# Linear attention with feature-major numerators in 64-column tiles, and denominators in a tile of their own

## The chip, the cores and the metric

One core of one Trainium2 chip runs the whole program. The metric is the device time in microseconds of that core, from three runs of the kernel before: 1599.53, 1598.25 and 1595.18 us, median 1598.25. The engines are TensorE (PE in the profile), VectorE (DVE), ScalarE (ACT), GpSimd (POOL) and SyncE (SP), which here issues every DMA.

## The reference

Two layers over 4 x 1024 tokens of 128 features. Stage 0 is a decayed linear attention of 16 heads of 8, stage 1 a mixture of 32 experts, stage 2 the attention that is changed, stage 3 a mixture of 16 experts. A residual sum and a layer norm end every stage. Stage 2 has 16 heads of 64 (`phi` is elu + 1):

```
q, k, v = phi(x @ Wq), phi(x @ Wk), x @ Wv            # per head 64 features
for t in tokens:                                      # per sequence
    S += outer(k_t, v_t);  z += k_t                   # S: 64 x 64, z: 64
    y_t = (q_t @ S) / (q_t @ z + 1e-6)
out = concat_heads(y) @ Wo
```

`phi(a)` is `max(a, 0) + min(exp(a), 1)`.

## The kernel before

All activations are float32. The tokens are cut into 8 groups of 512 (two groups a sequence), a group into NC = 4 chunks of CH = 128 tokens. The stages run one after the other, each over its 8 groups. Every engine has its own program, and semaphores order them. `schedule` (161) builds for each engine the loop over stages and groups: `main` is the work of a group, a list of units (`UNITS2` for stage 2), and `hook(u)` puts the steps of the previous group's end (`TAIL`, its numbers are distances in units) between units: output product `wo0` to `wo3`, residual, norm, and the routing of the next stage's experts, which is a chain of small VectorE operations (steps 0 to 8).

In stage 2 heads go in 8 pairs, 2 x 64 = 128 features. `main2` of each engine holds these units:
- `q` (8 units) and `kv` (4 a chunk): x @ W as three passes of split operands (`product`, 452). q comes out feature-major (128 features of a pair x 512 tokens), k and v token-major (128 tokens x 512 features). ScalarE makes relu and exp of q and k into `relu2` and `exp2`, VectorE makes `min(exp, 1) + relu` of them into `q2` and `k2` (`combine`); ScalarE copies v to `v2`, whose heads have 65 columns, the last one is 1.
- `kT` (2): transposes of k on TensorE, copied to `kT2` by VectorE.
- `sc` (4): scores k q of each head with 64-row tiles, two heads at a time in different halves of the array; VectorE multiplies the causal mask into `probs` (128 key tokens x 128 query tokens a head).
- `num` (3, in banks 4 to 6): for a pair of heads, q (stationary, 128 columns) times S (130 columns streamed: 64 and a sum for each head), and on top of it for each head probs (stationary, 128 columns) times v (65 columns streamed). The rows are query tokens. The 65th column is the denominator. VectorE adds 1e-6, inverts and multiplies into `y2`.
- `U` (3): the update k^T v of a pair, 128-column tiles, 130 columns streamed. It has blocks for a head's k with the other head's v, which nobody uses. ScalarE copies it to `u2`, VectorE adds the useful blocks to `S2`.
- `yT` (2): transposes of `y2` on TensorE, copied by ScalarE to `yT2`, which the tail's `wo` steps multiply with Wo into bank 6.

All units but `num` write the banks 0 to 3 in turn (`RING_JOBS`): TensorE may write job j when job j-4 is emptied, and `emptied` names the semaphore that says so. The order of a chunk is sc, U, yT of the chunk before, kT of the next, num, kv of the one after that. SyncE runs through a straight list of loads and then stores the outputs.

## Time and profile before

| | |
|---|---|
| median of 3 runs | 1598.25 us (1595.18 to 1599.53) |
| the profiled execution | 1599.8 us, span 1598.0 us |
| mean granted clock of TensorE | 0.976 |
| DVE busy | 977.9 us (61%) |
| ACT busy | 599.9 us (38%) |
| POOL busy | 393.3 us (25%) |

The span goes from the first to the last instruction of the profiled execution; its own time is longer by what lies around it. An engine's busy time is the union of its instructions. TensorE's weight loads are listed apart from its matmuls (PEld) and overlap them. A matmul in float32 appears as two records with a load each. In blocks of a timeline the ends overlap the next block's start, so distances from start to start tell what a block costs.

### The profile page before, as it was taken

How to read it: one execution, taken by the hardware profiler on the slowest of the kernel's cores; microseconds unless marked ns; L12 is line 12 of the kernel's file. 1: busy time of each engine (PE TensorE's matmuls, PEld its weight loads, DVE VectorE, ACT ScalarE, POOL GpSimd, SP SyncE). 2: the span in 40 equal slices, each digit the busy share in tenths (PEclk: the TensorE clock that was granted, in tenths of full speed). 3: DMA queues.
4: the chain of work that ended last, by engine and by line, in shares of the span. 5: the costliest groups of instructions: out<-in, count | busy, mean ns of one | idle time of the engine just before them, and what ended most of it. 6: DMA issues, size and time to landing. Idle time of an engine off the chain costs nothing.

```text
span 1598.0 us, 25811 instructions
## 1 busy us (share of the span) xinstructions
PE 1491.2 (93%) x8816; PEld 1165.8 (73%) x8816; DVE 977.9 (61%) x2358; ACT 599.9 (38%) x1115; POOL 393.3 (25%) x385
## 2 busy tenths in 40 slices
PE   8999899998899999997999989888999999889997
PEld 5666576766577777775978787868787878657775
DVE  4666666666755555555667565747575757475553
ACT  2111110114444444445343434343434343344443
POOL 2211111122455555551000000000000000145654
PEclk9999999999999999999999999999999999899999
DMA  7000000000000000001000000000000000000000
GB/s 270 1 1 1 1 0 0 1 1 0 1 1 1 1 0 0 1 1 45 1 1 1 1 2 1 2 2 1 1 2 1 1 1 1 1 1 14 14 14 14
DMA packets 3938, 16.10 MB, mean 10 GB/s; under 512 B 1544, under 2 KB 1552, under 8 KB 3088
## 3 DMA queue, kind: packets, MB, share of 16 engines
q1 hardware_dynamic: 3824, 14.63, 2.5%
q8 instruction: 65, 1.06, 0.3%
q14 instruction: 49, 0.40, 0.1%
HBM read 12.53 MB, written 2.10 MB: 9 GB/s over the span
## 4 chain that ended last, share of the span: by engine, by line
PE 75%; DVE 14%; issue 6%; ACT 3%; POOL 1%; DVEq 0%; DMA 0%; POOLq 0%; ACTq 0%; SPq 0%
PE bank L454 10%; PE bank L456 10%; PE bank L455 10%; PE bank L517 6%; PE bank L641 5%; PE bank L497 5%; PE bank L649 4%; PE bank L706 4%; PE bank L638 4%; PE bank L567 3%; PE bank L676 2%; PE bank L622 2%; PE bank L656 2%; PE bank L670 2%; PE bank L715 1%
## 5 line engine op out<-in xcount | busy, mean ns | idle before, releaser
L1014 DVE TENSOR_TENSOR ft<-fs,bank 128x512 f32<-128x512 f32 x192 | 132.0, 688 | 182.8 <-PE bank L456 175.7
L1259 POOL TENSOR_TENSOR h_lo<-y_or_h,h_hi 128x512 fp32r<-128x512 f32 x144 | 185.8, 1293 | 198.9 <-ACT h_hi L766 198.9
L840 ACT ACTIVATE fs<-bank 128x512 f32<-128x512 f32 x208 | 124.5, 598 | 261.7 <-PE bank L456 261.7
L454 PE MATMUL bank<-x_hi,w_hi 128*128 128x512 f32 x480 | 209.6, 437 | 7.1 <-issue 3.0
L456 PE MATMUL bank<-x_hi,w_lo 128*128 128x512 f32 x480 | 191.7, 399 | 0.0
L455 PE MATMUL bank<-x_lo,w_hi 128*128 128x512 f32 x480 | 190.7, 397 | 0.0
L641 PE MATMUL bank<-v,probs 128*128 128x65 f32 x1024 | 142.3, 262 | 0.0
L1326 POOL TENSOR_TENSOR rstd<-var,minus_half 128x4 f32<-128x4 f32 x32 | 32.5, 1017 | 427.1 <-DVE var L1221 427.1
L641 PEld LDWEIGHTS bank<-v,probs 128*128 128x128 f32 x1024 | 134.7, 192 | 0.0
L850 ACT ACTIVATE fs<-bank 128x512 f32<-128x512 f32 x128 | 78.7, 615 | 143.5 <-PE bank L456 142.9
L517 PE MATMUL bank<-probs,arena 128*128 128x128 f32 x1024 | 123.5, 276 | 0.7 <-DVE probs L960 0.7
L497 PE MATMUL bank<-arena 128*128 128x512 f32 x256 | 118.7, 597 | 1.7 <-DVE arena L952 1.7
L517 PEld LDWEIGHTS bank<-probs,arena 128*128 128x128 f32 x1024 | 118.2, 192 | 1.6 <-DVE probs L960 1.6
L454 PE MATMUL bank<-h_hi,w_hi 128*128 128x512 f32 x208 | 115.0, 553 | 3.4 <-POOL h_lo L1259 3.4
L454 PEld LDWEIGHTS bank<-x_hi,w_hi 128*128 128x128 f32 x480 | 92.3, 192 | 34.9 <-issue 15.2
L638 PE MATMUL bank<-S,arena 128*128 128x130 f32 x512 | 111.5, 299 | 0.0
L455 PEld LDWEIGHTS bank<-x_lo,w_hi 128*128 128x128 f32 x480 | 91.9, 191 | 26.9 <-issue 7.9
L881 ACT ACTIVATE u<-bank 128x390 f32<-128x390 f32 (+1 forms) x96 | 42.9, 461 | 174.6 <-PE bank L649 173.9
L456 PEld LDWEIGHTS bank<-x_hi,w_lo 128*128 128x128 f32 x480 | 91.5, 191 | 21.6
L1259 POOL TENSOR_TENSOR h_lo<-arena,h_hi 128x512 fp32r<-128x512 f32 x64 | 82.9, 1295 | 85.8 <-ACT h_hi L766 85.8
L960 DVE TENSOR_TENSOR probs<-bank,cst 128x512 f32<-128x512 f32 x128 | 87.1, 689 | 26.8 <-PE bank L497 24.1
L649 PE MATMUL bank<-v,cst 128*128 128x130 f32 x512 | 74.8, 302 | 28.7 <-DVE probs L1051 28.7
(157 smaller groups left out, 2881.8 us busy)
## 6 DMA issues: line engine op xcount, KB each, us to landing
w_ffn<-in_w SPq DMA_DIRECT2D x1, 3264.0 KB, 22.4
XT<-in_x SPq DMA_DIRECT2D x1, 2048.0 KB, 11.0
out<-XT SPq DMA_DIRECT2D x8, 256.0 KB, 2.0
w_ffn<-in_w SPq DMA_DIRECT2D x1, 1728.0 KB, 7.1
w<-in_w SPq DMA_DIRECT2D x1, 1536.0 KB, 7.8
w<-in_sel SPq DMA_DIRECT2D x1, 1152.0 KB, 15.6
cst<-in_cst SPq DMA_DIRECT2D x1, 1024.0 KB, 6.6
w2o<-in_w2o SPq DMA_DIRECT2D x1, 512.0 KB, 7.7
```

Source lines behind the costliest of these rows:

```text
L454: pe.matmul(out_, w, x, start=start, stop=False)
L455: pe.matmul(out_, w, x_rest, start=False, stop=False)
L456: return pe.matmul(out_, w_rest, x, start=False, stop=stop)
L497: pe.matmul(bank[m][:, :], kz[:, m, c * CH:(c + 1) * CH], qbd[:, c, :, :], start=True, stop=True).then_inc(a_score, 1)
L517: last = pe.matmul(oc, vpad[:, c % 2, h, :], probs[:, c % 2, h, :], start=False, stop=(h == H0 - 1))
L638: pe.matmul(bank[4 + m][:, o_:o_ + 2 * W], q2[:, p, c * CH:(c + 1) * CH], S2[:, p, :], start=True, stop=False)
L641: last = pe.matmul(bank[4 + m][:, o_ + h * W:o_ + (h + 1) * W], probs[:, c % 2, 2 * p + h, :], v2[:, c % 2, 2 * p + h, :], start=False, st ...
L649: last = pe.matmul(b[:, o_:o_ + 2 * W], k2[:, c % 2, p * P:(p + 1) * P], v2[:, c % 2, 2 * p:2 * p + 2, :], start=True, stop=True)
L840: act.activation(fs[:, s % 2, :], bank[s % 2][:, :], ACT.Silu).then_inc(f_s[i], 1)
L960: dve.tensor_tensor(probs[:, c % 2, 4 * m:4 * m + 4, :], bank[m][:, :].rearrange("p (h t) -> p h t", h=4), mask0[:, 4 * m:4 * m + 4, :], A ...
L1014: dve.tensor_tensor(dst, fs[:, s % 2, :], bank[2 + s % 2][:, :], ALU.mult).then_inc(f_t[i], 1)
L1259: pool.tensor_tensor(h_lo[:, s % 3, :], fh[s % 3], h_hi[:, s % 3, :].bitcast(F32), ALU.subtract).then_inc(f_hl[i], 1)
```

## The change

Numerators. S and v become stationary and q and probs are streamed, so that the rows are features of the head and the result needs no transpose. For two pairs (4 heads) the S part is four 64 x 64 tiles (row half by head h, column half by pair i), 128 columns streamed, into bank 4 + h; the v part is four matmuls with 128 x 64 tiles. `num` has 4 units. ScalarE copies the banks to `yn`.

Denominators. `v2` has 66 columns a head: 64 and two that are 1 and 0 (or 0 and 1), so that the last two columns of `S2` hold the sums of the two heads of a pair. A unit `den` streams q and probs past these two columns as stationary tiles, in four 32-partition strips of one bank. VectorE adds 1e-6 and inverts the whole bank half (128 x 256), SyncE stores the 8 used rows in DRAM and loads them again spread over 64 partitions each (`rb`), and GpSimd multiplies `yn` with `rb` into `yT2` (`divide`). For chunks 0 to 2 `divide` stands in the next chunk's `num` units, for chunk 3 in the tail of the next group (`y0`, `y1`).

State. `U` is computed per head with 64-column tiles and 66 columns streamed, so nothing is unused; VectorE adds it from PSUM to `S2`, whose layout is now pair x 66. `u2` is gone.

Feature map. ScalarE only makes exp, GpSimd takes the min with 1 in place, VectorE does `max(PSUM, 0) + exp`. The ring bank is free after this last step instead of after ScalarE's. kT is copied by ScalarE instead of VectorE.

Order. The scores of a chunk stand between the halves of the numerators of the chunk before; `den` and `U` stand at the end of a chunk. Wo's rows are loaded in another order by four DMAs. SyncE now runs through `schedule` like the other engines.

```
-PARTS = {"q": 1, "kv": 4, "kT": 2, "sc": 4, "num": 3, "U": 3, "yT": 2}
+PARTS = {"q": 1, "kv": 4, "kT": 2, "sc": 4, "num": 4, "den": 1, "U": 2}
 def units2():
-    order = [("q", p) for p in range(PAIRS)] + [("kv", 0), ("kv", 1), ("kT", 0)]
+    order = [("q", p, 0) for p in range(PAIRS)] + [("kv", 0, m) for m in range(4)]
+    order += [("kv", 1, 0), ("kv", 1, 1), ("kT", 0, 0), ("kT", 0, 1), ("kv", 1, 2), ("kv", 1, 3)]
+    order += [("sc", 0, m) for m in range(4)] + [("kT", 1, 0), ("kT", 1, 1)]
     for c in range(NC):
...
+        order += [("num", c, 0), ("num", c, 1)]
         if c + 1 < NC:
+            order += [("sc", c + 1, m) for m in range(4)]
+        order += [("num", c, 2), ("num", c, 3), ("den", c, 0), ("U", c, 0), ("U", c, 1)]
         if c + 2 < NC:
+            order += [("kv", c + 2, m) for m in range(4)] + [("kT", c + 2, 0), ("kT", c + 2, 1)]
...
-    (("wo0", 1.5), ("wo1", 6), ("wo2", 2), ("wo3", 2.5), ("r", 0), ("mean", 2), ("c", 2), ("sq", 0),
+    (("y0", 11), ("y1", 2), ("wo0", 3), ("wo1", 2), ("wo2", 2), ("wo3", 2), ("r", 2), ("mean", 2), ("c", 2),
...
@@ SyncE
+            def spread_denominators(g, c):
+                n, turn = g * NC + c, g * 2 + c // 2
+                wait_apart(sp, c_den, 2 * n + 2, passed_sp)
+                wait(sp, d_rb[c % 2], 32 * turn)
+                for h in range(2):
+                    rows = rden[h:97 + h:32, c % 2, :, :]
+                    sp.dma_start(den_rows[c % 2, :, h, :, :].rearrange("i q t -> q i t"), rows).then_inc(d_den[c % 2], 16)
+                wait_apart(sp, d_den[c % 2], 32 * (turn + 1), passed_sp)
+                wait(sp, c_yT, 2 * (n - 1))
+                for i in range(2):
+                    src = den_rows[c % 2, i:i + 1, :, :, :].rearrange("i h q t -> i (h q t)")
+                    sp.dma_start(rb[64 * i:64 * i + 64, c % 2, :, :, :].rearrange("p h q t -> p (h q t)"),
+                                 src.to_broadcast([64, 8 * CH])).then_inc(d_rb[c % 2], 16)
@@ TensorE, start of stage 3 (its wait for c_yT stays)
                                 pe.wait_ge(c_yT, NG * 8)
-                                pe.wait_ge(c_u, NG * 12)
+                                pe.wait_ge(c_add, NG * 8)
@@ TensorE, main2
                     elif step == "num":
                         if m == 0:
+                            wait(pe, c_yn, 2 * n)
+                            wait(pe, c_add, 2 * n)
...
+                        heads = [(i, h) for i in range(2) for h in range(2)]
+                        o_ = slice(m * CH, (m + 1) * CH)
+                        for i, h in heads:
+                            rows = slice(64 * h, 64 * h + 64)
+                            pe.matmul(bank[4 + h][64 * i:64 * i + 64, o_], S2[rows, 2 * m + i, 0:D2],
+                                      q2[rows, 2 * m + i, t0], start=True, stop=False)
...
+                        for h in range(2):
+                            for i in range(2):
+                                head = 2 * (2 * m + i) + h
+                                last = pe.matmul(bank[4 + h][64 * i:64 * i + 64, o_], v2[:, c % 2, head, 0:D2],
+                                                 probs[:, c % 2, head, :], start=False, stop=True)
...
+                    elif step == "den":
+                        for i in range(2):
+                            for q in range(4):
+                                p = 2 * q + i
+                                pe.matmul(b[32 * q:32 * q + 2, i * CH:(i + 1) * CH], S2[:, p, D2:VW], q2[:, p, t0],
+                                          start=True, stop=False)
                             for h in range(2):
+                                for q in range(4):
+                                    head = 2 * (2 * q + i) + h
+                                    last = pe.matmul(b[32 * q:32 * q + 2, i * CH:(i + 1) * CH],
+                                                     v2[:, c % 2, head, D2:VW], probs[:, c % 2, head, :],
+                                                     start=False, stop=(h == 1))
...
                     elif step == "U":
...
+                                head = 2 * (4 * m + t) + h
+                                last = pe.matmul(b[64 * h:64 * h + 64, t * VW:(t + 1) * VW],
+                                                 k2[:, c % 2, head * D2:(head + 1) * D2], v2[:, c % 2, head, :],
+                                                 start=True, stop=True)
@@ ScalarE, main2
-                    act.activation(relu2[:, m % 2, :], b[:, :], ACT.Relu)
-                    act.activation(exp2[:, m % 2, :], b[:, :], ACT.Exp).then_inc(c_er, 1)
+                    wait(act, c_comb, g * 16 + m - 3)
+                    act.activation(exp2[m % 4], b[:, :], ACT.Exp).then_inc(c_exp, 1)
...
+                    if step == "num" and m == 3:
+                        act.wait_ge(c_num, n + 1)
+                        wait(act, c_yT, 2 * (n - 1))
+                        for h in range(2):
+                            act.activation(yn[:, c % 2, h, :, :],
+                                           bank[4 + h][:, :].rearrange("p (q t) -> p q t", q=4),
+                                           ACT.Copy).then_inc(c_yn, 1)
@@ VectorE, main2
+                    dve.wait_ge(c_min, g * 16 + m + 1)
+                    dve.scalar_tensor_tensor(out=dst, in0=b[:, :], scalar=0.0, in1=exp2[m % 4],
+                                             op0=ALU.max, op1=ALU.add).then_inc(c_comb, 1)
...
+                    elif step == "den":
+                        dve.wait_ge(c_filled, g * JOBS + j + 1)
+                        dve.tensor_scalar(den2[:, :], b[:, 0:2 * CH], 1e-6, None, ALU.add).then_inc(c_den, 1)
+                        wait(dve, d_den[c % 2], 32 * (g * 2 + c // 2))
+                        dve.wait_ge(c_den, 2 * n + 1)
+                        dve.reciprocal(rden[:, c % 2, :, :].rearrange("p i t -> p (i t)"),
+                                       den2[:, :]).then_inc(c_den, 1)
+                    elif step == "U":
...
+                            dve.tensor_tensor(own, own, b[:, 0:4 * VW].rearrange("p (q w) -> p q w", q=4),
+                                              ALU.add).then_inc(c_add, 1)
@@ GpSimd
+            def divide(g, c, h):
+                n = g * NC + c
+                wait_apart(pool, c_yn, 2 * n + h + 1, passed_pool)
+                wait_apart(pool, d_rb[c % 2], 32 * (g * 2 + c // 2 + 1), passed_pool)
...
+                pool.tensor_tensor(yT2[:, :, c * CH:(c + 1) * CH].rearrange("p (q h) t -> p q h t", h=2)[:, :, h, :],
+                                   yn[:, c % 2, h, :, :], rb[:, c % 2, h, :, :], ALU.mult).then_inc(c_yT, 1)
...
+                    if step == "q" or (step == "kv" and m < 2):
+                        k = c if step == "q" else 8 + 2 * c + m
+                        wait_apart(pool, c_exp, g * 16 + k + 1, passed_pool)
+                        pool.tensor_scalar(exp2[k % 4], exp2[k % 4], 1.0, None, ALU.min).then_inc(c_min, 1)
+                    elif step == "num" and c and m >= 2:
+                        divide(g, c - 1, m - 2)
```

## Rows read from the trace of the kernel before

**Rows 1.** The page: TensorE's busy time, and the chain that ended last.
```profile
PE 1491.2 (93%) x8816; PEld 1165.8 (73%) x8816; DVE 977.9 (61%) x2358; ACT 599.9 (38%) x1115; POOL 393.3 (25%) x385
...
PE 75%; DVE 14%; issue 6%; ACT 3%; POOL 1%; DVEq 0%; DMA 0%; POOLq 0%; ACTq 0%; SPq 0%
```
**Rows 2.** Stage 2 as a window: length, busy PE, PEld, DVE, ACT, POOL, clock.
```profile
757.00:1375.00 618.00, 572.45 (x4378) 498.43 (x4376) 397.26 (x1058) 242.29 (x481) 21.62 (x22) 0.97 0.00 1
```
**Rows 3.** Timeline of TensorE, one chunk of stage 2: start, length, block.
```profile
1004.29 2.06 PE L649 MATMUL bank<-v,cst 128*128 128x130 f32 x16
1006.18 1.04 PE L656 MATMUL bank<-cst,y_or_h 128*128 128x128 f32 x8
...
1007.93 0.39 PE L638 MATMUL bank<-S,arena 128*128 128x130 f32 x2
...
1013.21 0.48 PE L454 MATMUL bank<-w_hi,x_hi 128*128 128x512 f32 x1
1013.52 0.40 PE L455 MATMUL bank<-w_lo,x_hi 128*128 128x512 f32 x1
1013.75 0.39 PE L456 MATMUL bank<-w_hi,x_lo 128*128 128x512 f32 x1
```
**Rows 4.** Waits of TensorE in stage 2: total, times, longest.
```profile
PE bank L649 <- DVE probs L1051: 28.7, 16, 4.0
PE bank L656 <- DVE y_or_h L1068: 7.8, 8, 1.0
PE bank L622 <- DVE arena L1044: 3.1, 7, 0.4
```
**Rows 5.** Timeline of TensorE, a chunk in which the masks were late.
```profile
1021.99 3.83 PE L649 MATMUL bank<-v,cst 128*128 128x130 f32 x16 [3.47 <-DVE probs L1051]
1025.62 1.91 PE L656 MATMUL bank<-cst,y_or_h 128*128 128x128 f32 x8
```
**Rows 6.** Timeline of TensorE, scores in 64-row tiles between blocks of 128 rows.
```profile
905.13 1.05 PE L670 MATMUL bank<-cst,sq 128*128 128x1 f32 x8
906.11 1.16 PE L622 MATMUL bank<-arena 64*128 64x128 f32 x16
907.20 0.94 PE L649 MATMUL bank<-v,cst 128*128 128x130 f32 x6
907.97 1.05 PE L676 MATMUL bank<-cst,rstd 128*128 128x128 f32 x8
908.87 0.83 PE L649 MATMUL bank<-v,cst 128*128 128x130 f32 x6
```
**Rows 7.** Groups of stage 2: shapes, count, busy us, mean ns, idle before.
```profile
L851 ACT ACTIVATE ft<-bank 128x512 f32<-128x512 f32 x116 | 71.6, 617 | 0.0
L1024 DVE SCALAR_TENSOR_TENSOR cst<-ft,fs 128x512 f32<-128x512 f32 x60 | 40.8, 692 | 21.7 <-ACT ft L851 20.9
L1082 DVE TENSOR_TENSOR S<-S,u 64x520 f32<-64x520 f32 x56 | 38.6, 689 | 0.4
L1062 DVE RECIPROCAL den<-den 128x6 f32<-128x6 f32 (+1 forms) x96 | 17.9, 187 | 3.3
L1253 POOL TENSOR_TENSOR x_lo<-XT,x_hi 128x512 fp32r<-128x512 f32 x8 | 10.3, 1285 | 212.6 <-ACT x_hi L756 212.6
L1329 POOL COPY XT<-xo 128x512 f32 (+1 forms) x7 | 4.3, 612 | 15.6 <-DVE xo L1230 15.6
L1115 DVE RECIPROCAL sg<-sg 128x64 f32<-128x64 f32 x7 | 3.9, 553 | 0.7 <-DVE sg L1114 0.6
```
**Rows 8.** DMA issues of the page: count, KB each, us to landing.
```profile
out<-XT SPq DMA_DIRECT2D x8, 256.0 KB, 2.0
...
x_group<-in_x SPq DMA_DIRECT2D x1, 256.0 KB, 2.8
```
**Rows 9.** Timeline of TensorE at the end of stage 2.
```profile
1370.31 1.07 PE L656 MATMUL bank<-cst,y_or_h 128*128 128x128 f32 x8 [1.01 <-DVE y_or_h L1068]
1372.11 3.59 PE L706 MATMUL bank<-arena,w2o 128*128 128x512 f32 x4 [0.74 <-ACT arena L885]
```

More of the change, by code:

```diff
@@ L39 @@
 H2, D2 = 16, 64
+VW = D2 + 2
 PAIRS = H2 // 2
@@ new lines, in main, with tail @@
+            def main(stage, g, par, hook):
+                if stage == 2 and isinstance(g, int) and g == 0:
+                    sp.wait_ge(f_d[0], NG * (NPAIR[0] + 1))
+                    sp.dma_start(w_f[1], a["w1"]).then_inc(d_w13[1], 16)
+                for u, (step, c, _) in enumerate(UNITS[stage]):
+                    hook(u)
+                    if stage == 2 and step == "den":
+                        spread_denominators(g, c)
+            def tail(stage, g, par, k):
+                if k == "xo" and stage == 3:
+                    sp.wait_ge(*stored(3, g))
+                    sp.dma_start(out[:, cols(g)], XT[:, cols(g)]).then_inc(d_out, 16)
@@ L447, in _ @@
+            schedule(sp, main, tail)
             sp.wait_ge(d_out, 16 * NG)
@@ L1075, in main2 @@
                         if par == 1 and c == NC - 1:
-                            dve.memset(S2[:, :, :], 0.0).then_inc(c_add, 1)
+                            dve.memset(own, 0.0).then_inc(c_add, 1)
                         else:
-                            dve.wait_ge(c_u, 3 * n + 3)
-                            for h in range(2):
-                                rows, w_ = slice(64 * h, 64 * h + 64), slice(h * W, (h + 1) * W)
-                                last = dve.tensor_tensor(S2[rows, :, w_], S2[rows, :, w_], u2[rows, :, w_], ALU.add)
```

205 lines of the change are left out of this document (79 added, 126 removed), and 3 rows, old and new, of the table TAIL.

## The prediction, made before the changed kernel ran

> **What bounds the kernel now.** The page says TensorE is busy for 93% of the span and holds 75% of the chain that ended last [rows 1]. The change lies in stage 2, so I ask what limits that stage: in its 618 us TensorE is busy for 572 us, VectorE for 397, ScalarE for 242 and GpSimd for 22 [rows 2]. The timeline of TensorE shows one 128-token chunk as a nearly closed row of blocks [rows 3]. Inside it a float32 matmul is two passes (a block of 16 matmuls is listed x32), and passes of 128-column stationary tiles follow each other at some 112 ns (8 in 0.90 us, line 676, [rows 6]), even where only 65 columns stream: the eight pairs of heads, 48 passes of which 32 stream 65 columns, take 5.28 us from 1007.93 to the next block, 110 ns each. So in the numerators it is the 128-column tile that is paid for and not the 65 columns. The rest of the stage is waiting: 28.7 us in which the state-update matmuls (line 649) wait for VectorE's masks and 7.8 us in which the row transposes (656) wait for the quotients [rows 4], after a long one of which TensorE also runs for a while at 1.2 instead of 2.4 GHz: 16 update passes then took 3.63 us (1021.99 to 1025.62) where they take 1.89 otherwise [rows 3, 5]; over the stage the granted clock is 0.97 of full [rows 2]. What decides is thus the number of rounds of passes on TensorE, then the waits between engines.
>
> **TensorE: what goes.** Per chunk the numerators (5.28 us), the updates with full tiles (1004.29 to 1006.18, 1.89 us) and the row transposes (half of the 1.75 us that two equal blocks of 8 transposes take from 1006.18 to 1007.93, 0.87 us) [rows 3]: 8.04 us.
>
> **TensorE: what comes.** The trace shows no 64-column or 2-column tile, but it shows two tiles at once: the scores use 64-row tiles, and their 16 passes take 1.09 us [rows 6]. To price that block, sum from 905.13 to 908.87: 3.74 us. At 112 ns a pass the 8 variance, 6 update and 8 rstd passes are 22 x 0.112 = 2.46 us, and the 16 score passes two at a time are 0.90, together 3.36. The rest, 0.38 us, is the two changes of tile shape, 0.19 us each. With 112 ns a round (128 streamed columns; for 66 columns and a 64-column load half, 56 ns, an estimate from the same pace) the new work per chunk is:
> the S part of the numerators, 16 matmuls of 64x64 tiles, 32 passes four at a time, 8 rounds, 0.90 us; the v part, 32 passes of 64-column tiles two at a time, 16 rounds, 1.79; denominators, 24 matmuls, 48 passes in four 32-column strips, 12 rounds, 1.34; updates, 32 passes two at a time, 16 rounds of 56 ns, 0.90. Together 4.93 us.
> Changes of shape: S and v parts alternate four times and the scores stand in their middle, so there are 12 changes a chunk where there were 2. Six of the ten new ones are between 64 and 128 rows, as measured: 6 x 0.19 = 1.14. Four change columns alone, which no row shows: between 0 and 0.19 each; I take the middle, 0.1. That makes 1.5 us (bounds 1.1 and 1.9).
> The sum is 6.45 us against 8.04: 1.6 us less per chunk (bounds 1.2 and 2.0), times 32 chunks 51 us less (38 to 64).
> The Trainium skill, "TensorEngine Tiling (Array Packing)", Key Properties, says that changing the tiling mode, as against the tile, drains TensorE. The trace agrees for row changes with its 0.19 us; by the rule all ten cost it, and the gain would be at the lower bound, 38 us.
>
> **The waits inside a group.** VectorE loses the copies of kT (ScalarE makes them now) and the quotients, and the state add shrinks from 2 x 689 ns over 520 columns. It gains an add over 256 columns (about 0.42 us, between the 187 ns of a small operation and those 689) and a reciprocal over 256: 187 ns for 6 columns and 553 for 64 give 6.3 ns a column, so 1.76 us [rows 7]. Per group this is less than before and VectorE stays far from full. But the order has new waits:
> (a) The two state adds are queued behind that reciprocal. From the end of the denominators: hand-overs of 0.1, 0.42, 1.76, then two adds of some 0.43: 3.2 us. TensorE covers 1.1 with the updates. Only between chunks 2 and 3 does nothing else follow, and the S part waits some 2.1 us, once a group; after chunks 0 and 1 keys and values (12 matmuls) cover it, but for some 0.4 us each.
> (b) The feature map becomes a chain of three: exp on ScalarE (617 ns), min on GpSimd, max-and-add from PSUM on VectorE (692, as line 1024 now) [rows 7], and the ring bank is free only at its end. One-input work of this size on GpSimd is 612 ns (the copy), two-input work 1285 [rows 7]; I take 0.65 for the min, by the copy, with 1285 as the other end. A product is 3 passes, 0.23 us apart [rows 3], 0.70 us. A bank is then held for 0.70 + 0.62 + 0.65 + 0.69 + 4 x 0.1 = 3.1 us, over 4 banks 0.77 us a product against 0.70: 0.6 us per group for the q products, and about as much at their start, where VectorE still does the adds of (a). No tail step of TensorE lies in the q products any more.
> (c) The last chunk's quotients: `wo0` waits for `y1`, and `y1` stands on GpSimd behind the min of the first key product of chunk 1. From the end of the denominators TensorE has updates to 1.1 us, q products to 7.9 (8 x 0.77 and the 0.6), keys and values of chunk 0 to 10.7 (4 x 0.70), two key products of chunk 1 at 11.4 and 12.1, transposes of kT to 13.0. The min is done at 11.4 + 0.1 + 0.62 + 0.1 + 0.65 = 12.9, `y1` (a two-input product, 1.29) at 14.2: 1.2 us.
> (d) Routing on VectorE before masks: the scores now stand between two halves of the numerators, which gives each mask about 2 us more, so of the 2 to 4 us at 649 I leave 0.5.
> (a) to (d) are 2.9 + 1.2 + 1.2 + 0.5 = 5.8 us a group, 46 us in the stage, where now 39.6 us are recorded [rows 4]: 6 us more (bounds 15 less and 20 more, if my hand-overs are off by 2 us a group). The DMA round trip of chunks 0 to 2 is hidden: 2.0 us to store and 2.8 to fetch by the nearest sizes [rows 8], some 7.5 us after the denominators with VectorE's part, while `divide` of chunk c-1 stands one chunk later. Behind a waiting `divide` on GpSimd are the mins of the next products; for chunk 2 `divide` ends at 10 us, when the first q of the next group needs its min at about 11 (updates, the wait of (a), numerators, denominators, updates, product and exp). GpSimd has room: 16 mins and 8 products are 20.7 us in a group of some 77 (618 / 8).
>
> **The start of stage 3.** Its first matmul waits for all products `c_yT`, and now nothing hides the round trip: 0.1 + 0.42 + 0.1 + 1.76 + 0.1 + 2.0 + 0.1 + 2.8 + 0.1 + 2 x 1.29 + 0.1 = 10.2 us after the last denominators, less 1.1 under the updates: 9.1 us, against 1.0 + 0.7 now [rows 9]. With the slower clock behind it I take 9 us more, once.
>
> **Sum.** -51 + 6 + 9 = -36 us on the profiled execution, whose own time is 1599.8 us (span 1598.0 and 1.8 around it): 1564. It stands 1.5 us above the median of the runs, so I predict 1562. About 0.3%, 5 us, is what a measurement can tell from no change.
>
> **Rivals.**
> A: passes start no faster than the trace ever shows them, one in 56 ns (two per 112 ns, rows 6), however many tiles there are. S part 1.79, v part 1.79, denominators 48 x 56 ns = 2.69, updates 1.79, changes 1.5: 9.6 us, 1.5 more than now, +49 us, with the other two terms 1662. It decides as soon as more than two passes ought to start in 112 ns. For it: no row has more than two. Against it: 56 ns is just half of the 112 ns that a pass takes alone, which two tiles side by side give by themselves and a limit on starts would give only by chance. The worse form, that column tiles share nothing and only row tiles do, makes the v part 3.58 and the denominators 5.38 us, 14.0 in all: +192 us, 1805.
> The Trainium skill, "TensorE: Matmul & The Clock Gate", section on 56 ns, has an issue cost of about 62 ns per matmul in one mode and a floor of about 25 ns in general. The trace's 56 ns on average contradicts the 62 here; by 25 ns the four at a time fit into 112.
> B: the min costs 1285 ns. Ten products in a row then come at 1.4 us instead of 0.77: 6 us per group, and 0.9 us at each kT of chunks 2 and 3, together 7.8 x 8 = 62 us: 1624, slower. Against it: one input from SBUF, and the 612 ns.
> C: the DMA round trip is some 5 us longer than 4.8 (small pieces of 512 bytes, 64 receivers). `divide` of chunk 2 then holds up the q products' mins, and `y0` those of the keys, about 4 us per group each past a slack of some 1 to 3 us: +50 us, 1612.
> D: changes between column shapes are free (-13 us) and the waits inside the groups shrink by a third (-15): 1534.
>
> **Chances.** Forecast 0.52 (its own range 1545 to 1582), D 0.14, A 0.14, B 0.09, C 0.11, half of it mild (1585 to 1600). The range 1530 to 1635 leaves out A and a little at the lower end. Faster by over 0.3%: the forecast, D and 0.02 of C, 0.68; same 0.04, the rest of the mild C; slower A, B and the full C, 0.28.
>
> **What would show it.** The timeline of TensorE: v-part passes in pairs and S-part passes in fours that start together, a chunk's numerators near 4.2 us with their changes, denominators near 1.4. If they start 56 ns apart, A. GpSimd's min row: 650 ns or 1285. Waits: S part on the adds of VectorE about 2 us eight times; `w2o` passes on GpSimd; one wait of 9 us at about the start of stage 3. The forecast is wrong if stage 2 does not get shorter by some 45 us or the denominators take over 2 us a chunk.

## The result: 4% slower, and all of it in stage 2

| | before | after |
|---|---|---|
| median | 1596.7 us (1594.5 to 1599.5) | 1662.4 us (1660.2 to 1666.4) |
| profiled execution, span | 1598.0 us | 1660.5 us |
| mean granted clock of TensorE | 0.976 | 0.963 |

The ratio is 1.0413, with a 95% interval of 1.0386 to 1.0441: 65.7 us more, where I had forecast 34 us less. In the profile's page of the changed kernel, the busy times and the chain of work that ended last stand so, to be read against [rows 1]:

```profile
PE 1485.0 (89%) x11120; PEld 1054.9 (64%) x11120; DVE 898.5 (54%) x2074; ACT 541.9 (33%) x955; POOL 657.1 (40%) x580
...
PE 69%; DVE 10%; POOL 10%; issue 7%; ACT 2%; DMA 2%; DVEq 0%; SPq 0%; POOLq 0%; ACTq 0%
PE bank L488 10%; PE bank L490 9%; PE bank L489 9%; PE bank L551 6%; PE bank L531 5%; POOL fs L1348 4%; PE bank L681 4%; PE bank L754 4%; PE bank L658 3%; POOL ft L1348 3%; PE bank L672 3%; PE bank L601 3%; PE bank L724 3%; PE bank L763 2%; PE bank L702 2%
```

TensorE's share of the chain fell from 75% to 69%, and GpSimd's min (line 1348) is now 7% of it. The window of stage 2 (span, then busy time of TensorE, its weight loads, VectorE, ScalarE, GpSimd, the granted clock, the DMA share) answers [rows 2]:

```profile
757.00:1440.00 683.00, 569.40 (x6739) 391.29 (x6738) 323.23 (x781) 191.54 (x337) 270.38 (x202) 0.94 0.10 27
```

Stage 2 took 618 us and takes 683: 65 us more, the whole difference. (Both windows leave out the first 29 us of the stage. From its own first product, at 728.08 and 727.86, to that of stage 3, at 1374.72 and 1438.76, it takes 647 and 711 us; ahead of it and behind it the two traces differ by less than 2 us.) TensorE is busy for 569 of them as before (572), part of that at a lower clock (0.94 against 0.97 granted), and part because a product that stands apart overlaps nothing: it is then busy for 0.97 us (990.39 to 991.36), where in a row one adds 0.70. VectorE has less work than before (323 us against 397), GpSimd more (270 against 22), and neither is near full. The time is in the waits of TensorE in stage 2 (engine, line, who ended the wait, us in total, times, longest), which answer [rows 4]:

```profile
PE bank L488 <- DVE arena L1070: 28.2, 48, 1.8
PE bank L646 <- DVE cst L1070: 14.8, 15, 1.6
PE bank L672 <- issue: 12.9, 8, 2.0
PE bank L773 <- DVE xo L1256: 11.2, 7, 1.7
PE bank L488 <- POOL arena L1337: 10.9, 1, 10.9
PE bank L754 <- POOL arena L1337: 10.0, 7, 1.7
PE bank L488 <- DVE S L1108: 7.1, 8, 1.1
PE bank L488 <- DVE cst L1070: 6.8, 14, 0.5
```

Line 1070 is VectorE's max-and-add, the last step of the feature map. Three of the eight rows name it. What VectorE itself waited for at that line says why (same columns, for VectorE):

```profile
DVE cst L1070 <- POOL fs L1348: 45.0, 30, 3.1
DVE arena L1070 <- POOL fs L1348: 33.8, 28, 5.8
DVE cst L1070 <- POOL ft L1348: 30.4, 16, 2.3
DVE arena L1070 <- POOL ft L1348: 21.3, 28, 0.8
```

That is 130.5 us in which VectorE stands behind GpSimd's min, with everything that is queued after it. The groups of GpSimd's instructions in stage 2 give the price (busy us, mean ns of one, then the idle time before them):

```profile
L1348 POOL TENSOR_SCALAR fs<-fs 128x512 f32<-128x512 f32 x58 | 85.5, 1486 | 54.4 <-ACT fs L898 54.4
L1348 POOL TENSOR_SCALAR ft<-ft 128x512 f32<-128x512 f32 x58 | 85.4, 1484 | 51.3 <-ACT ft L898 51.1
L1337 POOL TENSOR_TENSOR arena<-arena 128x512 f32<-128x512 f32 x64 | 80.4, 1272 | 140.0 <-DMA arena<-den_rows 140.0
```

The min takes 1485 ns, more than the 1272 of the two-input product in the last row, and more than the upper end of 1285 that I allowed. The timeline (start, duration, engine and line, idle time before and who ended it) shows the attention first, to be read against [rows 3], and then q products under the min:

```profile
966.25 0.45 PE L672 MATMUL bank<-arena,S 64*64 64x128 f32 x8
966.63 0.66 PE L681 MATMUL bank<-probs,v 128*64 128x128 f32 x8
...
968.18 2.06 PE L658 MATMUL bank<-arena 64*128 64x128 f32 x32
...
972.10 0.40 PE L689 MATMUL bank<-arena,S 128*2 128x128 f32 x8
...
973.52 0.69 PE L702 MATMUL bank<-v,cst 128*64 128x66 f32 x16
...
983.72 1.15 PE L702 MATMUL bank<-v,cst 128*64 128x66 f32 x32
...
988.94 0.49 PE L488 MATMUL bank<-x_hi,w_hi 128*128 128x512 f32 x1 [0.87 <-DVE arena L1070]
...
989.58 2.94 POOL L1348 TENSOR_SCALAR ft<-ft 128x512 f32<-128x512 f32 x2
989.65 0.69 DVE L1070 SCALAR_TENSOR_TENSOR arena<-bank,fs 128x512 f32<-128x512 f32 x1 [0.76 <-POOL fs L1348]
...
990.39 0.50 PE L488 MATMUL bank<-x_hi,w_hi 128*128 128x512 f32 x1 [0.49 <-DVE arena L1070]
```

GpSimd goes from min to min without a gap (two in 2.94 us), and TensorE starts a product every 1.45 us where it needs 0.70.

The attention itself went as planned. From 966.25 to 968.18 are 1.93 us for half a chunk's numerators, 3.86 for the chunk; the denominators take 1.42 us (972.10 to 973.52), and the updates 1.08 in an undisturbed chunk (from 983.72 to the next block at 984.80).

### The profile page after: what moved, and what is told of

The parts are those of the page before. It is cut to its first block, busy times and chain, and to the rows that moved or that the text cites. A ratio compares the mean times of both kernels' runs of the same rounds, so it can differ in the third digit from the quotient of the medians.

```text
span 1660.5 us, 30389 instructions
## 1 busy us (share of the span) xinstructions
PE 1485.0 (89%) x11120; PEld 1054.9 (64%) x11120; DVE 898.5 (54%) x2074; ACT 541.9 (33%) x955; POOL 657.1 (40%) x580
## 4 chain that ended last, share of the span: by engine, by line
PE 69%; DVE 10%; POOL 10%; issue 7%; ACT 2%; DMA 2%; DVEq 0%; SPq 0%; POOLq 0%; ACTq 0%
PE bank L488 10%; PE bank L490 9%; PE bank L489 9%; PE bank L551 6%; PE bank L531 5%; POOL fs L1348 4%; PE bank L681 4%; PE bank L754 4%; PE bank L658 3%; POOL ft L1348 3%; PE bank L672 3%; PE bank L601 3%; PE bank L724 3%; PE bank L763 2%; PE bank L702 2%
## 5 line engine op out<-in xcount | busy, mean ns | idle before, releaser
L888 ACT ACTIVATE fs<-bank 128x512 f32<-128x512 f32 x208 | 124.4, 598 | 270.9 <-PE bank L490 270.8
L1092 DVE TENSOR_TENSOR probs<-bank,cst 128x512 f32<-128x512 f32 x128 | 82.7, 686 | 123.3 <-PE bank L658 120.8
L1337 POOL TENSOR_TENSOR arena<-arena 128x512 f32<-128x512 f32 x64 | 80.4, 1272 | 140.0 <-DMA arena<-den_rows 140.0
L1348 POOL TENSOR_SCALAR fs<-fs 128x512 f32<-128x512 f32 x64 | 94.3, 1486 | 59.8 <-ACT fs L898 59.8
L1348 POOL TENSOR_SCALAR ft<-ft 128x512 f32<-128x512 f32 x64 | 94.3, 1484 | 57.8 <-ACT ft L898 57.7
L1008 DVE TENSOR_TENSOR probs<-bank,cst 128x512 f32<-128x512 f32 x128 | 87.1, 689 | 26.8 <-PE bank L531 24.1
L814 ACT ACTIVATE h_hi<-y_or_h 128x512 fp32r<-128x512 f32 x144 | 88.9, 623 | 16.8 <-DVE y_or_h L1033 15.7
L1033 DVE TENSOR_TENSOR y_or_h<-ft,bank 128x512 f32<-128x512 f32 x136 | 91.9, 681 | 0.2
```

What stands on the lines that cost most here:

```text
L814: act.activation(h_hi[:, s % 3, :], fh[s % 3], ACT.Copy).then_inc(f_hh[i], 1)
L888: act.activation(fs[:, s % 2, :], bank[s % 2][:, :], ACT.Silu).then_inc(f_s[i], 1)
L1008: dve.tensor_tensor(probs[:, c % 2, 4 * m:4 * m + 4, :], bank[m][:, :].rearrange("p (h t) -> p h t", h=4), mask0[:, 4 * m:4 * m + 4, :], A ...
L1033: dve.tensor_tensor(fh[s % 3], ft[:, s % 2, :], bank[4 + s % 2][:, :], ALU.mult).then_inc(f_h[i], 1)
L1348: pool.tensor_scalar(exp2[k % 4], exp2[k % 4], 1.0, None, ALU.min).then_inc(c_min, 1)
```

## The experiments

Theory after the result: the change to the attention gains what it was meant to, and the feature map, above all the min on GpSimd, loses more. Rivals: the new order of the units, the DMA round trip or the column tiles lose it, and the min only rides along. In what follows T1 and T2 are the first and second theory of the expectation beside it, and ratios are to the kernel before.

### One part off, or one part alone

**e1_oldphi**: the changed kernel with the feature map of before.

```
-                    act.activation(exp2[m % 4], b[:, :], ACT.Exp).then_inc(c_exp, 1)
+                    act.activation(relu2[:, m % 2, :], b[:, :], ACT.Relu)
+                    act.activation(exp2[:, m % 2, :], b[:, :], ACT.Exp).then_inc(c_er, 1)
...
-                        pool.tensor_scalar(exp2[k % 4], exp2[k % 4], 1.0, None, ALU.min).then_inc(c_min, 1)
...
```

> The changed kernel with the feature map of before (relu and exp on ScalarE, min and add on VectorE, bank free after ScalarE). Theory 1: two ScalarE operations are 1.23 us a product, still above TensorE's 0.70 and just 0.22 below the present 1.45, so it gives back 12 x 8 x 0.22 = 21 us and the transposes' waits, 10 us: 1625 to 1645. Theory 2: no gain, 1655 to 1665.

Measured 1585.4 us (1584.0 to 1586.7), ratio to before 0.9923 [0.9894, 0.9952]. Both theories missed: the feature map costs 77 us, more than the whole loss, and the rest of the change gains 12 against the kernel before.

**e2_nomin**: GpSimd is taken out of the chain, VectorE waits for ScalarE's exp; the cap at 1 is left out.

```
-                        pool.tensor_scalar(exp2[k % 4], exp2[k % 4], 1.0, None, ALU.min).then_inc(c_min, 1)
...
-                    dve.wait_ge(c_min, g * 16 + m + 1)
+                    dve.wait_ge(c_exp, g * 16 + m + 1)
```

> The changed kernel without the min of the feature map: VectorE adds max(a, 0) to the uncapped exp, GpSimd does nothing there (so exp is not capped at 1). Theory 1, the min on GpSimd at 1.49 us a product sets the pace of q, k products and holds the ring banks: they come at 0.75 to 0.8 us instead of 1.45, TensorE loses the 53 us of waits on line 1070 and about half of the extra time at 1.2 GHz, 1575 to 1590 us. Theory 2, the loss lies in the other new waits (state adds, products after the DMA round trip, start of stage 3) and min is only one link that others replace: 1630 us or more.

Measured 1552.7 us (1549.8 to 1555.7), ratio 0.9719 [0.9673, 0.9764], well below even the first theory's 1575. The min costs 110 us. The longest waits of TensorE in stage 2 of this run:

```profile
PE bank L672 <- issue: 13.3, 8, 2.0
PE bank L488 <- POOL arena L1337: 10.9, 1, 10.9
PE bank L488 <- DVE S L1108: 8.6, 9, 1.2
PE bank L718 <- ACT sq L953: 5.4, 7, 0.8
PE bank L488 <- DVE probs L1092: 4.8, 6, 1.0
PE bank L646 <- DVE cst L1070: 3.7, 5, 0.8
```

The waits for line 1070 at q products are gone, that of the transposes fell from 14.8 to 3.7 us, those at 754 (quotients) and 773 (router) are gone too. The rows at 672, at the start of stage 3 (10.9), for the state `S` and at 718 (5.4 in both traces) stand much as they were, so they are not the min's. The wait for the masks (`probs`) has grown from 0.2 to 4.8 us: presumably it was hidden behind the min. TensorE is busy for 522 us of this stage (757 to 1333), where it was busy for 572 before the change.

**e8_min_twice**: two mins, one after the other, for each product.

> The changed kernel with the min done twice (the second changes nothing). Theory 1: about 12 products a group wait for GpSimd in full, 12 x 1.55 x 8 = 150 us more, and some more at the transposes of chunks 2 and 3: 1800 to 1850 us. Theory 2: GpSimd is busy for 40% only and takes most of it in its idle time: below 1700.

Measured 1879.3 us, ratio 1.1763 [1.1729, 1.1797], beyond T1's range. The first min costs 110 us, the second 217. Its price is not constant: the first costs less than its own time (128 x 1.485 = 190 us), so part of it hides in slack; the second costs more, for the granted clock also falls, to 0.88 over the run and 0.78 in stage 2.

**e4_before_newphi**: the kernel before with the new feature map alone (the diff of e1 turned round, in the old kernel).

> The kernel before with the feature map of the change alone (exp on ScalarE, min on GpSimd, max and add from PSUM on VectorE, bank free after VectorE). Theory 1: products at 1.49 instead of 1.23 us, 12 x 8 x 0.26 = 25 us, of which the output products standing among the q products hide a part: 1605 to 1625. Theory 2: nothing, 1597.

Measured 1665.2 us (1664.1 to 1666.3), ratio 1.0423 [1.0392, 1.0453]: 67 us more than before, where neither theory had over 27, and of the size of the 77 in the other kernel. So the loss needs neither the column tiles nor the DMA nor the new order.

**e9_micro**: the kernel before with a list of single GpSimd operations ahead of it, each waiting for the one before it.

```
+                one(pool.tensor_scalar(mt[:, 0:512], mt[:, 0:512], 1.0, None, ALU.min))
+                one(pool.tensor_scalar(mt[:, 0:256], mt[:, 0:256], 1.0, None, ALU.min))
+                one(pool.tensor_scalar(mt[:, 0:128], mt[:, 0:128], 1.0, None, ALU.min))
+                one(pool.tensor_scalar(mt[:, 512:1024], mt[:, 0:512], 1.0, None, ALU.min))
+                one(pool.tensor_scalar(mt[:, 0:512], mt[:, 0:512], 1.0, None, ALU.mult))
+                one(pool.tensor_scalar(mt[:, 0:512], mt[:, 0:512], 0.0, None, ALU.add))
+                one(pool.tensor_tensor(mt[:, 0:512], mt[:, 0:512], mt[:, 512:1024], ALU.mult))
...
```

> The kernel before with a list of single GpSimd operations on a scratch tile ahead of its work, twice, to find what makes the min cost 1485 ns. Theory 1, tensor_scalar as such is slow on GpSimd: min, multiply and add over 512 columns are all near 1485, 256 columns near 800. Theory 2, the comparison is what is slow: min 1485, multiply and add near the 612 of the copy. Theory 3, writing in place costs: min into another place is near 612 to 1285.

The timeline of GpSimd, second round of the list:

```profile
16.08 1.49 POOL L1348 TENSOR_SCALAR ft<-ft 128x512 f32<-128x512 f32 x1
17.65 0.84 POOL L1349 TENSOR_SCALAR ft<-ft 128x256 f32<-128x256 f32 x1
18.58 0.52 POOL L1350 TENSOR_SCALAR ft<-ft 128x128 f32<-128x128 f32 x1
19.18 1.48 POOL L1351 TENSOR_SCALAR ft<-ft 128x512 f32<-128x512 f32 x1
20.75 1.49 POOL L1352 TENSOR_SCALAR ft<-ft 128x512 f32<-128x512 f32 x1
22.32 1.50 POOL L1353 TENSOR_SCALAR ft<-ft 128x512 f32<-128x512 f32 x1
...
23.91 1.27 POOL L1354 TENSOR_TENSOR ft<-ft 128x512 f32<-128x512 f32 x1
...
26.04 0.61 POOL L1356 COPY ft<-ft 128x512 f32<-128x512 f32 x1
```

The min takes 1.48 to 1.49 us outside any chain, in place or not, and a multiplication and an addition with a constant (lines 1352 and 1353, with no VectorE instruction beside them) take 1.49 and 1.50: the first theory holds. It grows by 0.65 us for 256 more columns (0.84 to 1.49), so about 0.2 us of it is fixed. (In the first round the multiplication took 1.80 us, beside a row of one-input operations of VectorE.) So it is the instruction and no disturbance: on GpSimd a one-input operation with a constant is no copy (0.61). The Trainium skill, "GPSIMD Engine Reference", Engine selection, says that two-input work is about twice as slow here as on VectorE and one-input work runs roughly at line rate. By that the min ought to be cheaper than the two-input product. For the copy (0.61 against 1.27 us) the trace agrees, for the min (1.49) it does not, and the measurement decides.

### Pace or latency, and where

**e10_mix**: every second product takes the old way (relu and exp on ScalarE), the others GpSimd's min. GpSimd has then 0.75 us of work a product on average, ScalarE 0.9.

> The changed kernel with the feature map shared: every second product goes the old way (relu and exp on ScalarE, min and add on VectorE), the others through GpSimd's min. Per two products ScalarE has 1.85 us and GpSimd 1.49, so 0.93 us a product against 1.45 (all new), 1.23 (all old, 1585 us) and 0.75 (no min, 1553). Theory 1, the pace of the slowest engine of the feature map decides: on the line through the last two, 67 us per us of pace, 1565 +- 6. Theory 2, it is the longer chain behind each bank that decides (the min's latency is still in every second one): 1595 or more.

Measured 1613.0 us, ratio 1.0091 [1.0064, 1.0119]. By the pace of the slowest engine it should have come near the forecast. It didn't: q products are 0.7 to 0.8 us apart but for one gap of 2.0 us a group, and the transposes still wait for the key products (18.6 us, where the changed kernel has 14.8). The second theory, 1595 or more, holds. The chain's length counts too.

**e13_copy_for_min**: GpSimd copies where it took the min, at just the price of my forecast.

```
-                        pool.tensor_scalar(exp2[k % 4], exp2[k % 4], 1.0, None, ALU.min).then_inc(c_min, 1)
+                        pool.tensor_copy(exp2[k % 4], exp2[k % 4]).then_inc(c_min, 1)
```

> Changed kernel, but GpSimd copies the exponentials in place (the 612 ns operation that my forecast priced the min by) instead of capping them at 1; that cap is left out. T1 (the min's size was the only term of the forecast that was wrong): the forecast's own case, 1562 us, within 1553 to 1570; q products come every 0.70 to 0.80 us, the wait of the kT transposes for the key product's combine falls from 14.8 us to some 5 us. T2 (a third engine in the chain is dear by its hand-overs, whatever its operation lasts): 1580 us or more, against 1552.7 where GpSimd is left out of the chain.

Measured 1592.1 us (1588.0 to 1593.6), ratio 0.9959 [0.994, 0.9977]; a copy took 616 ns. So my theory of one wrong number falls. With its own number the forecast is still 30 us too low; a third engine in the chain costs 39 us even when its work is short.

**e16_copy_then_busy**: the same copy, its result signalled at once, and then two copies for nobody, so that GpSimd's time per product is some 1.5 us but its answer still comes after 0.6.

```
+                        pool.tensor_copy(busy[:, 432:864], busy[:, 0:432]).then_inc(c_mid, 1)
+                        pool.tensor_copy(busy[:, 864:1024], busy[:, 0:160]).then_inc(c_mid, 1)
```

> As the run with the copy, but after each copy, when the result is already signalled, GpSimd also copies 432 and then 160 columns of a tile that nobody reads: about 0.9 us more of its time a product (some 1.5 us in all, as the min takes), while the answer of each product still comes after 0.6 us. The cap at 1 is left out. T1 (pace: where products follow each other the engine that takes longest per product sets the rhythm): q products 1.4 to 1.5 us apart from the fifth on as with the min, some 30 us over the run with the copy plus what the slower clock adds, 1590 to 1610; the wait of the transposes for the key product stays small, under 8 us. T2 (latency: only the length of the chain that holds a bank counts): within 6 us of the run with the copy.

Measured 1636.3 us (1633.7 to 1638.3), ratio 1.024 [1.0219, 1.0262]: above T1's range, and 44 us over the copy run for pace alone, where T1 had 30 and the slower clock. (The clock has no part in it: stage 2 was granted 0.96 here and 0.95 in the copy run.) The q products are 1.31 us apart (the filler was a little short), and the transposes' wait stays near that of the run with the copy (11.0 against 9.6 us). The min has both effects: 39 us for being in the chain at all, 44 for its pace, and the 26 that are left go to its 0.9 us of longer answer and 0.14 of rhythm. Together 110, the last by subtraction.

**e17_min_q_only** and **e18_min_k_only**: the min in the q products alone, and in the key products alone; the other cap is left out.

> Changed kernel, GpSimd caps only the exponentials of the q products; those of the keys are left uncapped (part of the computation left out). T1 (the q products' rhythm is what costs): of the 110 us between no min (1552.7) and both (1662) most lie here: 28 us of waits between q products in 48 of them, 1.45 us apart, plus the slower clock behind them: 1610 to 1630. T2 (the key products cost more, because the transposes of kT and the last quotients stand behind each): 1575 to 1600.

> The other half: GpSimd caps only the exponentials of the key products, those of the q products stay uncapped (left out). T1: waits of the kT transposes for the combine (14.8 us against 3.7), of w2o for the quotients behind the min (10.0), of the tail's matmul for VectorE (11.2) remain, 36 us less the 4 of the no-min run, in all 1585 to 1600. T2: 1610 to 1635. If the two costs are independent, this run and the one with q alone lie together 110 us above two times the no-min run (each above 1552.7); well under 110 together would mean that each alone hides in slack that they share.

Measured 1604.9 us (1604.6 to 1609.1) and 1612.2 (1610.6 to 1618.2): 52 and 60 us over the run without a min, together 112, where both at once cost 110. The two costs add up, and the keys, of which only two follow each other, cost the more. For the q products both theories missed (1610 to 1630, and 1575 to 1600); for the keys the second holds.

The traces say where in a group. I took the time from the first update matmul (line 702) of a chunk to that of the next, as the mean of groups 2 to 7:

| us | chunk 0 to 1 | 1 to 2 | 2 to 3 | 3 to 0 of the next | group |
|---|---|---|---|---|---|
| no min | 14.2 | 16.8 | 8.8 | 35.7 | 75.5 |
| min for q only | 14.4 | 16.7 | 8.6 | 42.1 | 81.6 |
| min for k only | 19.5 | 15.5 | 8.6 | 39.3 | 82.8 |
| copy for both | 17.5 | 16.0 | 9.7 | 37.9 | 81.0 |
| copy, then busy | 15.8 | 16.5 | 9.3 | 44.8 | 86.4 |
| the changed kernel | 19.6 | 15.6 | 8.8 | 45.0 | 89.0 |

8 x (89.0 - 75.5) = 108 us, all of the 110. The stretch from chunk 3 to the next group holds the q products; that from 0 to 1 holds key products and tail steps, and no q product. The row of the run with the busy GpSimd tells the two effects of the min apart: pace alone costs as much at the q products as the min does (44.8 against 45.0, where the copy has 37.9) and nothing from 0 to 1 (15.8); there it is the long answer that costs (19.6). Here is the stretch from 0 to 1, without a min and with the min for k only, from the timelines of VectorE and TensorE. Without:

```profile
982.61 0.69 DVE L1070 SCALAR_TENSOR_TENSOR cst<-bank,fs 128x512 f32<-128x512 f32 x1 [0.72 <-ACT fs L898]
...
983.21 0.68 DVE L1256 TENSOR_TENSOR xo<-r,bank 128x512 f32<-128x512 f32 x1
...
983.95 1.06 PE L773 MATMUL bank<-w_route,xo 128*128 128x16 f32 x8
...
985.86 0.45 PE L672 MATMUL bank<-arena,S 64*64 64x128 f32 x8
```

With the min for k only (the matmul blocks before it start 22.6 us later than above):

```profile
1005.35 1.49 POOL L1351 TENSOR_SCALAR fs<-fs 128x512 f32<-128x512 f32 x1 [4.74 <-ACT fs L898]
...
1006.87 0.69 DVE L1073 SCALAR_TENSOR_TENSOR cst<-bank,fs 128x512 f32<-128x512 f32 x1 [2.40 <-POOL fs L1351]
1007.48 0.68 DVE L1259 TENSOR_TENSOR xo<-r,bank 128x512 f32<-128x512 f32 x1
...
1008.21 1.49 PE L773 MATMUL bank<-w_route,xo 128*128 128x16 f32 x8 [1.68 <-DVE xo L1259]
1008.42 0.61 POOL L1377 COPY XT<-xo 128x512 f32 x1 [1.58 <-DVE xo L1259]
1008.99 1.48 POOL L1351 TENSOR_SCALAR fs<-fs 128x512 f32<-128x512 f32 x1
...
1011.35 1.09 PE L646 MATMUL bank<-cst 128*128 128x128 f32 x4 [0.70 <-DVE cst L1073]
...
1012.37 0.71 PE L672 MATMUL bank<-arena,S 64*64 64x128 f32 x8
...
1013.00 1.12 PE L681 MATMUL bank<-probs,v 128*64 128x128 f32 x8
```

Read it in three steps. VectorE's max-and-add stands at the head of its queue and waits 2.40 us for GpSimd; `xo`, a tail step that has nothing to do with the min, stands behind it, and the router matmuls (773) behind `xo`: they start 1.7 us late. The second min starts at 1008.99, 2.2 us after the first has ended, for GpSimd takes its steps in order too and had to copy `xo` between them; so the transposes (646) wait again. And after that the numerators take 0.71 us for the block that took 0.45, and 1.12 for the 0.66: after these waits TensorE runs at 1.2 instead of 2.4 GHz for a while (granted clock 0.56 from 1008 to 1014, and 1.00 from 980 to 986 in the run without a min). Over stage 2 the granted clock is 0.93 with the min for k, 0.97 with the min for q alone and 0.97 without: the q products 1.45 us apart kept the full clock (1.00 from 986.5 to 999.5 in the changed kernel).

### Other places for the min, and a better kernel

**e14_min_on_vector**: VectorE takes the min itself, just ahead of its max-and-add; GpSimd has only the quotients.

```
+                    dve.wait_ge(c_exp, g * 16 + m + 1)
+                    dve.tensor_scalar(exp2[m % 4], exp2[m % 4], 1.0, None, ALU.min).then_inc(c_min, 1)
```

> Changed kernel with the min at 1 on VectorE, in place in SBUF, just ahead of the max-and-add; GpSimd has only the quotients. T1: one-input work of this size from SBUF takes VectorE 0.48 to 0.69 us (rows of the profile); the chain is 0.5 to 0.9 us shorter than with GpSimd, VectorE's own time per product 1.2 to 1.4 us. If 0.48: product rhythm 1.2 us against 0.70 without a min, 0.5 us for four q products a group and 0.5 us at each kT wait: 12 to 30 us over the 1552.7 without a min, 1562 to 1583. T2: the min on VectorE is as dear as on GpSimd since masks and state adds queue behind it: 1600 or more.

Measured 1598.9 us (1597.3 to 1603.3), ratio 1.0018 [1.0005, 1.0031]: no change against before and 64 us better than on GpSimd, but 16 us above T1's range and just under T2's. The min is 0.42 us here, 3.5 times shorter than on GpSimd, and products are 1.06 us apart. Part of the miss shows in the timelines of VectorE and GpSimd:

```profile
967.10 0.42 DVE L1070 TENSOR_SCALAR fs<-fs 128x512 f32<-128x512 f32 x1
967.55 0.69 DVE L1072 SCALAR_TENSOR_TENSOR arena<-bank,fs 128x512 f32<-128x512 f32 x1
968.16 0.92 DVE L1070 TENSOR_SCALAR ft<-ft 128x512 f32<-128x512 f32 x1
...
967.52 2.70 POOL L1339 TENSOR_TENSOR arena<-arena 128x512 f32<-128x512 f32 x2 [5.57 <-DMA arena<-den_rows]
```

Of 128 mins 108 take under 0.43 us. The other 20 take 0.77 to 1.48, and every one of them lies beside a quotient product of GpSimd (here two of them, 967.52 to 970.22) and ends 0.28 us after one of those has ended. VectorE's max-and-add, with one input from PSUM, keeps its 0.69 beside the same products. The Trainium skill, "SBUF — State Buffer", Who interferes with whom, says that a one-input VectorE operation of the kind that uses both of its ports and a GpSimd operation lock each other out, and whoever comes second waits for the other's end; these 20 rows agree. It is 12 us in all (65.9 against 128 x 0.42), not the whole difference.

**e5_oldphi_st3**: e1, and the wait for all quotients at the start of stage 3 moved from TensorE's first matmul to the ScalarE and VectorE steps that first write where the quotients are read.

```
-                                pe.wait_ge(c_yT, NG * 8)
...
+                    act.wait_ge(c_yT, NG * 8)
...
+                        dve.wait_ge(c_yT, NG * 8)
```

> The changed kernel with the old feature map, as the run before at 1585, and with TensorE's wait for the last products at the start of stage 3 moved to the engines that overwrite their buffers (ScalarE before its first split of a hidden, VectorE before its third). Theory 1: the 10.7 us wait is real and comes back but for 1 to 2 us: 1575 to 1577. Theory 2: the first group of stage 3 waits for its split weights anyway: 1582 or more.

Measured 1576.3 us (1571.9 to 1580.7), ratio 0.9869 [0.9835, 0.9903]: 9 us less than e1, as T1 had it. The 10.9 us in the waits above are on the path, and the edit takes most of them off it.

**e6_oldphi_order**: e1, and in units 0 and 2 of the numerators the v part ahead of the S part, so that two changes of tile shape a chunk fall away and S is needed later.

```
+                        v_first = m % 2 == 0
+                        for part in (("v", "S") if v_first else ("S", "v")):
+                            if part == "S":
+                                if m == 0:
+                                    wait(pe, c_add, 2 * n)
```

> The changed kernel with the old feature map (1585), and with the v part ahead of the S part in the first and third unit of the numerators. That takes out two changes between 64 and 128 rows per chunk and puts 0.6 us of work ahead of the wait for the state adds. Theory 1, each change costs 0.19 us: 32 x 2 x 0.19 = 12 us less, and 8 x 0.6 = 5 us less of waiting: 1568 to 1573. Theory 2, changes cost nothing on the path: 1580 to 1586.

Measured 1574.2 us (1572.3 to 1576.2), ratio 0.9853 [0.9829, 0.9877]: 11 us less than e1, just above T1's range and well under T2's. Half a chunk's numerators take 1.78 us (931.59 to 933.37) instead of 1.93, so the two changes of shape that fell away gave 0.15 us each, 10 us in 32 chunks; the wait for the state adds is hardly shorter (12.0 us against 13.3 in e1). The 11 us are not these changes alone: the granted clock of stage 2 is 0.98 here and 0.96 in e1, and the waits of products for the old feature map's exp are longer (13.0 us against 7.2).

**e7_oldphi_all**: e1 with both edits.

> Changed kernel with the old feature map (relu and exp on ScalarE, min and add on VectorE), the v parts first in two units of the numerators, and stage 3's wait for the last quotients moved off TensorE. T1: gains of the two edits (11.1 and 9.1 us alone against 1585.4) add up: 1563 to 1568. T2: they overlap: 1570 to 1575.

Measured 1567.0 us (1565.2 to 1571.1), ratio to before 0.9807 [0.9789, 0.9825]: the gains add up but for 2 us, as T1 had it. This is the best kernel that computes all of the reference: 31 us under before and 95 under the change.

**e15_min_on_vector_all** and **e19_mix_on_vector_all**: the same two edits, with the min on VectorE for all products, and for every second one.

> Min on VectorE, and the two edits that were run with the old feature map: the v parts ahead of the S parts in the first and third unit of the numerators (11 us there), and stage 3's wait for the last quotients moved from TensorE's first matmul to ScalarE and VectorE (9 us there). T1: the two gains add up, 15 to 22 us under the run with the min on VectorE alone. T2: they hide each other's time (the added rhythm of VectorE fills the gap that the order had): under 10 us.

> As the run before it, but every second product has the new feature map with the min on VectorE (418 ns in the trace of that run), the others the old one: ScalarE 0.9 us a product on average, VectorE 0.9, where the old map has 1.2 and 0.69. T1 (the busiest engine of the chain and the chain's length both shrink a little): 1555 to 1566. T2 (VectorE is queued already and pays for its 0.42 us more in masks and state adds): 1570 to 1580.

Measured 1583.4 us (1582.9 to 1585.0), ratio 0.9912 [0.9894, 0.993], and 1575.9 (1574.1 to 1577.6), ratio 0.9862 [0.9844, 0.9881]. In the first the edits gain 15.4 us too, as T1 had it; the second lies in T2's range. Both are over the 1567.0 of the old feature map. VectorE has the least to spare of the helpers (busy for 963 us with the min, 926 with the old map, where ScalarE, with the relu, has 592); that this is the reason is argued and not tested. The old map is not free either: e1 lies 33 us above the run without a min.

## Why the prediction was wrong, step by step

- **TensorE's terms: right.** I had 6.45 us of new work a chunk, changes of shape included; the trace has 3.86 + 1.42 + 1.08 = 6.36. Part of that is luck: the numerators with their changes were forecast at 4.2, the denominators at 1.34 and the updates at 0.90, and the misses cancel. Without a min TensorE is busy for 50 us less in the stage, where I had 51. Four tiles at once do share the time (rival A falls: the denominators take 1.42 us, not 2.7; that its sum, 1662, is just the time that was measured is chance).
- **(a) The state adds behind the reciprocal: right.** Reciprocal 1.75 us (1.76 predicted), the add of 1e-6 0.42 (0.42), the wait of the S part 12.9 us in eight times, 1.6 on average and 2.0 at most (2.1 each). The profile names no releaser for it, but the S part at 976.97 starts 0.1 us after the two adds have ended (976.17, 0.70 us), and in e6 the same wait stands as `PE bank L680 <- DVE S L1115`.
- **(b) The feature map's chain: the step that failed, twice over.** First its number: I priced GpSimd's min by the copy, 0.65 us with 1.285 as the upper end, and it is 1.485. Rival B had the mechanism, with a chance of 0.09, and its 1624 was 38 us too low. Second its reach: I counted a longer chain only as a bank held longer. With a GpSimd step of 0.62 us my forecast's case is 1592 us and not 1562. What I had not counted is what stands in line behind the two waiting engines: VectorE's tail steps and so the router's matmuls, the transposes of kT behind each pair of key products, and the slower clock after these waits. The forecast had for the min's part in (b) and (c) 2.4 us a group, 19 us; the runs show 39 with the short step and 110 with the real one.
- **(c) The last quotients behind a min: right in place and size.** `wo0` waited 10.0 us in 7 groups, 1.4 each; I had 1.2. With the copy, a step as short as the one I had priced, it was 8.4 us, 1.2 each.
- **(d) The masks: right.** Of the 28.7 us at 649 none is left at the updates; 4.8 us stand at the q products in the run without a min.
- **The start of stage 3: right.** 10.9 us once, 9.1 forecast. Moved off TensorE, it gave 9 back.
- **The DMA round trip: hidden, as forecast**, but for that once; fetching takes 3.9 us in the median (`arena<-den_rows` in the page's DMA issues) where I had 2.8. Rival C did not happen.
- **The sum.** Forecast was a gain of 36 us, 55 without the min's 19. Measured without a min are 44; of the 11 between, 9 are waits that I had not listed (718 for a square 5.4 us, 646 for a key product 3.7). The min then takes 110.

Of the 110, the recorded waits of TensorE explain about 60 (113 us in the changed kernel's stage 2, 53 without a min) and the clock about 24 (0.06 x 683 us against 0.03 x 577, good to some 7 us for two digits). How the remaining 26 us divide is not settled.

## What to carry over

Price an operation by a row of the same operation on the same engine; where there is none, the upper end of the range must lie above the dearest neighbour, for here a one-input min cost more than a two-input product. When a step of a chain moves to another engine, count three things: its pace where such steps follow each other, its answer time where one stands alone, and what is queued behind each engine that now waits for it. A change in several parts should be tried in parts: here the attention gained 12 to 44 us and the feature map lost 77 to 110, and the one number of the whole showed neither.

## What the hardware showed that I had not expected

- GpSimd takes 1.48 to 1.50 us for a min, a product or a sum with a constant over 128 x 512 float32, 0.84 over 256 columns and 0.52 over 128, beside 1.27 for a product of two tiles and 0.61 for a copy. VectorE takes 0.42 for the same min.
- VectorE's 0.42 us min becomes up to 1.48 us beside a two-input product of GpSimd.
- Float32 tiles of two columns in four strips ran side by side: 48 passes of the denominators in 1.42 us, 30 ns each, where a pass alone takes 112 [rows 6].
- A wait of TensorE can cost more than its length: after the waits of 1 to 2 us behind the key products its blocks took 1.6 times as long for some microseconds (0.71 for 0.45, 1.12 for 0.66).
